# Heads stage of a four-layer graph network: row operations on VectorE, the norm on ScalarE, eight buffers

**Profile.** How to read it: one execution, slowest core, us unless ns; L and a number is a source line. 1 busy time by engine, 2 the same in 40 slices (tenths; PEclk the granted TensorE clock), 3 DMA queues, 4 the chain that set the end, 5 groups by cost and what they waited for, 6 DMA issues and landing times. The chain is left out here.

```text
span 3867.4 us, 61950 instructions
## 1 busy us (share of the span) xinstructions
PE 3342.1 (86%) x15228; PEld 2503.0 (65%) x15228; DVE 2606.6 (67%) x5789; ACT 1348.5 (35%) x3065; POOL 2115.8 (55%) x2380
## 2 busy tenths in 40 slices
PE   6999999939999799999677997677796769985998
PEld 4888888826666577777424886666585237751776
DVE  5333333339999599999814998677444668853898
ACT  0111111118999466666433111222112212221222
POOL 1111111156666499998744774777675657755332
PEclk9999999969999899999888998666798989998999
DMA  3333333355555344444386775677453879978898
GB/s 114 118 115 116 117 116 116 115 163 152 164 161 152 117 144 145 145 142 144 126 276 229 219 217 172 195 220 218 132 169 90 295 270 308 310 274 308 279 299 263
DMA packets 400003, 717.73 MB, mean 186 GB/s; under 512 B 101230, under 2 KB 103837, under 8 KB 399774
## 3 DMA queue, kind: packets, MB, share of 16 engines
q1 hardware_dynamic: 333610, 524.76, 41.8%
q0 software_dynamic: 66288, 191.78, 16.4%
HBM read 421.49 MB, written 294.76 MB: 185 GB/s over the span
## 5 line engine op out<-in xcount | busy, mean ns | idle before, releaser
L445 DVE TENSOR_TENSOR sort_res<-sort_p_out,sort_bias 128x512 f32<-128x512 f32 x158 | 109.3, 692 | 391.4 <-PE sort_p_out L242 391.4
L242 PE MATMUL sort_p_out<-sort_w_lo,sort_xT_hi 128*128 128x512 f32 x948 | 371.6, 392 | 0.0
L242 PE MATMUL sort_p_out<-sort_w_hi,sort_xT_hi 128*128 128x512 f32 x948 | 371.2, 392 | 0.0
L548 POOL CAST sort_pos_i<-sort_rank 125x1 int32 (+1 forms) x80 | 16.9, 212 | 571.6 <-DVE sort_rank L434 514.8
L242 PE MATMUL sort_p_out<-sort_w_hi,sort_xT_lo 128*128 128x512 f32 x948 | 271.7, 408 | 0.0
L242 PEld LDWEIGHTS sort_p_out<-sort_w_lo,sort_xT_hi 128*128 128x128 f32 x948 | 178.6, 188 | 40.6
L242 PEld LDWEIGHTS sort_p_out<-sort_w_hi,sort_xT_hi 128*128 128x128 f32 x948 | 178.5, 188 | 39.9
L520 ACT COPY sort_res<-sort_p_out 128x512 f32<-128x512 f32 x79 | 46.5, 588 | 416.3 <-PE sort_p_out L242 416.3
L242 PEld LDWEIGHTS sort_p_out<-sort_w_hi,sort_xT_lo 128*128 128x128 f32 x948 | 166.5, 189 | 26.4
L927 DVE COPY sums_res<-sums_p_sum 128x512 f32<-128x512 f32 x158 | 108.1, 690 | 89.1 <-DMA sums<-sums_res 66.9
L1908 POOL TENSOR_TENSOR heads_yt<-heads_yt,heads_xt 128x512 f32<-128x512 f32 x79 | 118.1, 1496 | 57.2 <-DVE heads_yt L1943 57.2
(11 more groups left out here) (468 smaller groups left out, 10800.7 us busy)
## 6 DMA issues: line engine op xcount, KB each, us to landing
sums<-sums_res SPq DMA_DIRECT2D x237, 256.0 KB, 4.5
from_src<-sort_res SPq DMA_DIRECT2D x79, 256.0 KB, 2.0
from_dst<-sort_res SPq DMA_DIRECT2D x79, 256.0 KB, 2.6
from_x<-sort_res SPq DMA_DIRECT2D x79, 256.0 KB, 2.0
sums<-messages_res SPq DMA_DIRECT2D x79, 256.0 KB, 2.1
update_fx<-from_x SPq DMA_DIRECT2D x79, 256.0 KB, 2.6
x<-update_res SPq DMA_DIRECT2D x79, 256.0 KB, 4.0
conv_xt<-x SPq DMA_DIRECT2D x79, 256.0 KB, 2.9
```

The lines of the kernel that those rows point to most:

```text
L242: ins = nc.tensor.matmul(out, x_half[:, i, :], w_half[:, j, :], start=n == 0, stop=n == len(products) - 1)
L445: nc.vector.tensor_tensor(res[n][s % 2][:, :], p_out[n][:, :], bias[n][:, :], ALU.add)\
```

**Old kernel.**

- time, median of 3: 3867.59 us
- the profiled execution, its span: 3869.06 us, 3867.4 us
- busy over the span: PE, DVE, ACT, POOL: 86%, 67%, 35%, 55%
- heads stage, first load issue of y to last multiply by the scale row: 2401.1 to 2724.4 us
- stretch of 2440 to 2700 us (260 us): busy PE, DVE, ACT, POOL: 197.9, 187.0, 74.2, 184.3 us
- the same stretch: granted TensorE clock, DMA busy share, rate: 0.67, 0.76, 219 GB/s
- the same stretch, tiles (multiplies by the scale row): 66
- ScalarE per tile there: copy of the transpose, Ln, Exp: 0.572, 0.295, 0.203 us

**Reference program.**

```python
# end of layer 1: batch norm over all nodes of (conv_out + h_attn + h)
_batchnorm(z, g, b) = (z - mean(z, 0)) * rsqrt(var(z, 0) + EPS) * g + b
x2 = _layernorm(x1 + _L1_gnn_ref(x1, ...), axis=-1)      # row by row, eps 1e-5
# start of layer 2, for each of the 8 heads h
Wx = x2 @ Ws[h] + Wb[h]                                   # 512 -> 64
s  = Wx[v_tgt] @ a_w[h, :64] + Wx[v_src] @ a_w[h, 64:] + a_b[h]
```

**Modification.** The sum of y and x leaves GpSimd, which now runs nothing in this stage, and becomes three VectorE operations in one round. The last operation of the norm (subtract the mean, times the inverse root) leaves VectorE for a ScalarE activation with a scale and a bias, the bias being made by a 128x1 VectorE operation a round earlier. Input buffers go from 4 to 8 each, the norm's small buffers from 2 to 4, the unroll from 4 to 8, and the store of x2 comes a round earlier in SP's program.

```diff
--- before.py
+++ after.py
@@ -1847,19 +1847,19 @@
         scale, shift, tmp = st.sb("scale", [P, KC]), st.sb("shift", [P, KC]), st.sb("tmp", [P, KC])
         diag = st.sb("diag", [P, 2, KC, P])
         scale_row, shift_row = st.sb("scale_row", [P, D]), st.sb("shift_row", [P, D])
-        xt, yt = st.slots(st.sb, "xt", 4, [P, D]), st.slots(st.sb, "yt", 4, [P, D])
+        xt, yt = st.slots(st.sb, "xt", 8, [P, D]), st.slots(st.sb, "yt", 8, [P, D])
         res, xT = st.slots(st.sb, "res", 2, [P, D]), Halves(st, "xT", [P, KC, P], 1)
         xf, xf_made = st.slots(st.sb, "xf", 2, [P, KC, P]), st.sem("xf_made")
         out, out_uv = st.sb("out", [P, D]), st.slots(st.sb, "out_uv", 2, [P, 2 * HEADS])
         p_row, p_out = st.slots(st.ps, "p_row", 2), st.ps("p_out")
         p_turn, p_uv = st.slots(st.ps, "p_turn", 2), st.slots(st.ps, "p_uv", 2)
         weights, moments, step, prep, spread = (st.sem(n) for n in ("weights", "moments", "step", "prep", "spread"))
-        x_in, y_in = st.slots(st.sem, "x_in", 4), st.slots(st.sem, "y_in", 4)
+        x_in, y_in = st.slots(st.sem, "x_in", 8), st.slots(st.sem, "y_in", 8)
         x_stored, uv_stored, out_stored = (st.slots(st.sem, "x_stored", 2), st.slots(st.sem, "uv_stored", 2),
                                            st.sem("out_stored"))
         scaled, shifted, summed, turned, product, out_made, uv_product, uv_made = (
             st.sem(n) for n in ("scaled", "shifted", "summed", "turned", "product", "out_made", "uv_product", "uv_made"))
-        norm = LayerNorm(nc, st, c, "norm")
+        norm = LayerNorm(nc, st, c, "norm", 4)
 
         with nc.Block() as block:
             @block.sync
@@ -1870,9 +1870,9 @@
                     .then_inc(weights, 16)
 
                 def load(t, s):
-                    wait(sp, summed, t - 3)
+                    wait(sp, summed, t - 7)
                     sp.dma_start(xt[s][:, :], rows(x1, t)).then_inc(x_in[s], 16)
-                    wait(sp, norm.made, t - 3)
+                    wait(sp, norm.made, t - 7)
                     sp.dma_start(yt[s][:, :], rows(y, t)).then_inc(y_in[s], 16)
 
                 def store_x(t, s):
@@ -1884,30 +1884,15 @@
                     sp.dma_start(rows(uv, t), out_uv[s % 2][:, :]).then_inc(uv_stored[s % 2], 16)
 
                 def store_out(t, s):
-                    if s == 0:
+                    if s % 4 == 0:
                         wait(sp, out_made, t + 4)
                         sp.dma_start(rows(wx, t), out[:, :]).then_inc(out_stored, 16)
 
-                over_tiles(sp, NT, 4, (0, load), (4, store_x), (6, store_uv), (7, store_out))
+                over_tiles(sp, NT, 8, (0, load), (3, store_x), (6, store_uv), (7, store_out))
                 for stored in (x_stored, uv_stored):
                     for s in range(2):
                         sp.wait_ge(stored[s], 16 * len(range(s, NT, 2)))
                 sp.wait_ge(out_stored, 16 * len(range(0, NT, 4)))
-
-            @block.gpsimd
-            def _(pool):
-                pool.wait_ge(prep, 3)
-
-                def shift(t, s):
-                    wait(pool, x_in[s], landed(t, s, 4))
-                    nc.gpsimd.tensor_tensor(xt[s][:, :], xt[s][:, :], shift_row[:, :], ALU.add).then_inc(shifted, 1)
-
-                def add(t, s):
-                    wait(pool, scaled, t + 1)
-                    wait(pool, shifted, t + 1)
-                    nc.gpsimd.tensor_tensor(yt[s][:, :], yt[s][:, :], xt[s][:, :], ALU.add).then_inc(summed, 1)
-
-                over_tiles(pool, NT, 4, (0, shift), (1, add))
 
             @block.vector
             def _(dve):
@@ -1933,23 +1918,27 @@
                 dve.wait_ge(prep, 3)
 
                 def rest(t, s):
-                    if s == 0:
+                    if s % 4 == 0:
                         wait(dve, xT.hi_made, t + 4)
                         wait(dve, product, t)
                         rest_of_blocks(nc, xT.lo[0][:, :, :], p_turn[0], xT.hi[0][:, :, :]).then_inc(xT.made, 4)
 
                 def scale_y(t, s):
-                    wait(dve, y_in[s], landed(t, s, 4))
+                    wait(dve, y_in[s], landed(t, s, 8))
                     nc.vector.tensor_tensor(yt[s][:, :], yt[s][:, :], scale_row[:, :], ALU.mult).then_inc(scaled, 1)
+
+                def add_shift(t, s):
+                    wait(dve, x_in[s], landed(t, s, 8))
+                    nc.vector.tensor_tensor(xt[s][:, :], xt[s][:, :], shift_row[:, :], ALU.add).then_inc(shifted, 1)
+
+                def add(t, s):
+                    wait(dve, scaled, t + 1)
+                    wait(dve, shifted, t + 1)
+                    nc.vector.tensor_tensor(yt[s][:, :], yt[s][:, :], xt[s][:, :], ALU.add).then_inc(summed, 1)
 
                 def norm_sums(t, s):
                     wait(dve, summed, t + 1)
-                    norm.sums(dve, yt[s][:, :], t, s % 2)
-
-                def norm_scale(t, s):
-                    wait(dve, turned, t - 1)
-                    wait(dve, x_stored[s % 2], landed(t, s % 2, 2) - 16)
-                    norm.scale(dve, res[s % 2][:, :], yt[s][:, :], t, s % 2)
+                    norm.sums(dve, yt[s][:, :], t, s % 4)
 
                 def evacuate_uv(t, s):
                     wait(dve, uv_product, t + 1)
@@ -1958,13 +1947,13 @@
                         .then_inc(uv_made, 1)
 
                 def evacuate(t, s):
-                    if s == 0:
+                    if s % 4 == 0:
                         wait(dve, product, t + 4)
                         wait(dve, out_stored, 4 * t)
                         nc.vector.tensor_tensor(out[:, :], p_out[:, :], bias[:, :], ALU.add).then_inc(out_made, 4)
 
-                over_tiles(dve, NT, 4, (1, norm_sums), (0, scale_y), (2, norm_scale), (4, evacuate_uv), (5, evacuate),
-                           (3, rest))
+                over_tiles(dve, NT, 8, (5, evacuate_uv), (6, evacuate), (0, add_shift), (0, scale_y),
+                           (1, lambda t, s: norm.scale_on_act(dve, t, s % 4)), (0, add), (0, norm_sums), (3, rest))
 
             @block.scalar
             def _(act):
@@ -1973,16 +1962,21 @@
                 act.wait_ge(step, 1)
                 nc.scalar.activation(tmp[:, :], tmp[:, :], ACT.Exp, scale=-0.5).then_inc(step, 1)
 
+                def norm_scale(t, s):
+                    wait(act, turned, t - 1)
+                    wait(act, x_stored[s % 2], landed(t, s % 2, 2) - 16)
+                    norm.finish_on_act(act, res[s % 2][:, :], yt[s][:, :], t, s % 4)
+
                 def copy_turned(t, s):
                     wait(act, turned, t + 1)
                     wait(act, uv_product, t - 1)
                     nc.scalar.copy(xf[s % 2][:, :, :], p_turn[s % 2][:, :].rearrange("p (k m) -> p k m", k=KC))\
                         .then_inc(xf_made, 1)
-                    if s == 0:
+                    if s % 4 == 0:
                         wait(act, product, t)
                         copy_blocks(nc, xT.hi[0][:, :, :], p_turn[0]).then_inc(xT.hi_made, 4)
 
-                over_tiles(act, NT, 4, (1, lambda t, s: norm.root(act, t, s % 2)), (3, copy_turned))
+                over_tiles(act, NT, 8, (1, lambda t, s: norm.root(act, t, s % 4)), (3, copy_turned), (2, norm_scale))
 
             @block.tensor
             def _(pe):
@@ -1997,7 +1991,7 @@
                 def turn(t, s):
                     wait(pe, norm.made, t + 1)
                     wait(pe, xf_made, t - 1)
-                    if s == 2:
+                    if s % 4 == 2:
                         wait(pe, xT.made, t + 2)
                     turn_blocks(nc, c, p_turn[s % 2], res[s % 2]).then_inc(turned, 1)
 
@@ -2010,12 +2004,12 @@
                     ins.then_inc(uv_product, 1)
 
                 def multiply(t, s):
-                    if s == 0:
+                    if s % 4 == 0:
                         wait(pe, xT.made, t + 4)
                         wait(pe, out_made, t)
                         multiply_halves(nc, p_out[:, :], xT, 0, range(KC), w_halves, range(KC)).then_inc(product, 4)
 
-                over_tiles(pe, NT, 4, (3, turn), (4, multiply_uv), (4, multiply))
+                over_tiles(pe, NT, 8, (3, turn), (4, multiply_uv), (4, multiply))
 
 
 class TurnedWeights:
```

**Forecast.** The prediction took VectorE's bound of 3.3 us a tile, alone saving 79 x 0.6 = 47 us (3820 us). Expecting part kept back, it put the tile at 3.55 us: 79 x 0.37 = 29 us saved, 3839 us, range 3818 to 3868 us.

**Outcome.** New time over old: 0.9974, so close to no change.

The changed kernel took 3859.75 us (median of 12 runs) against 3869.23 us for the kernel before (12 runs): a ratio of 0.9974, 95% interval 0.9965 to 0.9983. That is 10.1 us, with an interval of 6.6 to 13.5 us, where 29 us were forecast. The profiled execution spans 3857.8 us.

A forecast was written before the change was run, and what follows sets the result against it.

The forecast's parts named there:

- a ring of hand-overs: Heads stage before: short hand-overs between VectorE, GpSimd and ScalarE set the pace, 3.92 us a tile, with no engine full.
- the multiply would fall back to 0.66 us: VectorE's multiply, stretched to a median of 1.13 us, returns to its undisturbed 0.66 us, giving back 0.45 us.
- the norm take 0.82 us on ScalarE: The norm's last step moves to ScalarE at 0.82 us; ScalarE at about 2.0 us is not the limit.
- VectorE's bound of 3.3 us a tile: VectorE's work of 3.17 us plus some 0.15 us of waits on its own results; alone it would give 3820 us.
- the sum: VectorE's work per tile: 2.83 us, less 0.45 and 0.59, plus two additions at 0.66 and a bias of 0.06: 3.17 us.
- What is kept back of it: Part of the 47 us saving VectorE alone would allow was expected lost in the heads stage, putting the tile at 3.55 us.
- The store ahead of the loads: In SP's queue, loads are issued only after the store behind ScalarE, and land 3.1 us later.
- TensorE's burst every fourth tile: TensorE, at 3.0 us per tile, delays the transposes by its burst, with them ScalarE, the store and the loads.
- The way to a slower kernel: Loads wait for ScalarE's norm four tiles earlier; 5.5 us landings give 4.4 us a tile, in half the rounds 3882 us.

**Why the prediction was wrong in size.**

The forecast was 3839 us, range 3818 to 3868 us; 3859.75 us lies in the range, but the saving was 10.1 us where 29 us were forecast. Below, "of 260" is the stretch from 2440 to 2700 us of a profile, in the middle of the stage, in which the changed kernel works about 69.5 tiles. "A tile" is the time from the first to the last multiply by the scale row, divided by 78: 3.92 us before, 3.74 us after, 3.55 us in the forecast. Those 0.19 us a tile are 15 of the 19 us that were missing.

The main cause of the measured outcome: the change cleared the stage of its hand-overs with GpSimd, but left two waits in lists that an engine works in order, and they took most of the gain. The transfer queue stands 99.8 us of 260 in front of the store of x2 until ScalarE's norm is done, with the loads behind it. VectorE begins each round by taking out the uv product, which TensorE has often not finished. VectorE waited 15.1 us of 260 for loads and 9.0 us for the uv product. With the three stores a round later and the uv product taken out in the middle of the round, and no work less, the kernel took 3837.2 us, 0.9918 of before, and a tile fell from 3.74 to 3.40 us. Either edit alone left the tile at 3.67 to 3.69 us, because the other wait filled the room.

Point by point:

- That a ring of hand-overs, not a full engine, set the pace before: no run speaks against it, and none breaks the ring alone. With eight buffers alone the kernel before took 3865.1 us (0.9985), and GpSimd's wait moved from loads (27.5 to 10.7 us of 260) to VectorE's multiply (47.5 to 62.7 us).
- That the multiply would fall back to 0.66 us and the norm take 0.82 us on ScalarE: nearly, 0.69 and 0.82 us. In the trace of before, a multiply that started at 2508.32 us, while a GpSimd addition ran until 2509.38, took 1.61 us, ending 0.55 us behind it, and the VectorE statistics of one input took at most 0.70 us throughout. The Trainium skill, SBUF — State Buffer, section "SBUF: two separate sides", says that a VectorE operation with two SBUF inputs and a GpSimd operation that reads SBUF hold a shared port pair in turn, for the whole instruction. By that rule, the trace agrees.
- VectorE's bound of 3.3 us a tile: borne out. Busy time was 3.28 us a tile where the sum had 3.17: the additions lasted 0.69 and not 0.66 us and the bias operation 0.15 and not 0.06, though the next operation starts while they still run. With both waits relieved the tile was 3.40 us, and VectorE waited 8.0 us of the 240 us from 2440 to 2680 for other engines and transfers, 0.11 us a tile. That leaves 3.29. Of the saving that the bound allows, the run with both edits had 40 us by the tile (78 x 0.52) and 31.7 us by its time.
- What is kept back of it, put at 0.25 us to reach 3.55 us a tile: this is the term that failed. It came out at 3.74 - 3.3 = 0.44 us. The store ahead of the loads was named in the prediction, and it is real (15.1 / 69.5 = 0.22 us a tile of waiting for loads). What was left out of the sum is the uv product. VectorE's wait for it stood in the profile of before, of 260:

```profile
DVE heads_out_uv L1957 <- PE heads_p_uv L2008: 27.6, 17, 2.4
```

  The change moved its removal to the head of VectorE's round, where VectorE still idles 10.4 us in front of it, 0.15 us a tile. The Trainium skill, Perfetto Trace Analysis, section "Optimization Strategy", says to look for the gaps on the engine to be sped up and for the semaphore that each waits on. The trace agrees with that advice: the gap of 9.0 us for the uv product is the one that the sum lacked.
- That TensorE's burst every fourth tile would delay the transposes, with them ScalarE, the store and the loads: this path is in the trace. ScalarE's copy of the transposes waited 40.2 us of 260 for TensorE, and the transfer queue stood still for 3.0 to 5.2 us 17 times, about once in four tiles as the bursts come. What the prediction did not have is the second path from the same burst. Each of VectorE's 10 waits for the uv product ended 1.3 to 1.6 us after one. Neither path is forced on the stage: TensorE was busy 216 us of 260 in the fastest run and 210 us in the changed kernel, at a granted clock of 0.75 and 0.68. The places of the stores and of one small operation in their lists decide whether VectorE waits.
- The way to a slower kernel (landings of 5.5 us on the ring) did not come: the loads of y landed in 3.5 us as a median, 5.4 us at the most.
- Where the gain came from: eight buffers alone gave 5.8 us (interval 1.9 to 9.3) of the change's 10.1 us (6.6 to 13.5). As waits here hide each other, such shares need not add up. The change also issues the store of x2 a round earlier, and with that store put back the ratio to before was 0.9956 (interval 0.9940 to 0.9973) and a tile 3.66 us. With the shift row's addition put back on GpSimd the kernel took 3860.5 us (0.9971), as fast as the changed one, though VectorE was busy 200 us of 260 instead of 228. So that part of moving the work neither gained nor cost. What the last addition and the norm on ScalarE brought was not tried.

One thing stays open. Of the 14 us that the tiles gained (305.5 to 291.7 us for 78), 1.8 us went at the two ends of the stage. By the profiles the stage lost 12.0 us and, with both edits, 38.4 us, while the times say 10.1 and 31.7 us (interval 26 to 38). Behind the stage the profile of before needs 1126.4 us and those of the changed kernel and the six variants 1129.2 to 1135.0 us, also the variant that changes nothing but buffers. Whether that is one low reading of before or something that a changed stage leaves behind can't be told from one profile of each.

**What to carry to other kernels.**

In a list that an engine or a queue works in order, place each operation by how late its input may be, not by where it belongs logically: an operation that waits for another engine goes behind work that is ready, and a store that waits for a result goes behind the loads of the next rounds, or far enough back.

Before crediting a change with an engine's freed time, add up every wait of the engine that will be the bound, small instructions too. Two waits in one round can hide each other, so try the two cures together before giving either up: here they gave 0.07 and 0.05 us a tile alone, and 0.34 us together.

**What the runs showed of the hardware.**

- TensorE's granted clock was higher with the same instructions per tile where the tiles came closer together. Over 2440 to 2680 us the kernel with all stores a round later had a mean clock of 0.70 and TensorE busy 194.5 us for 65.4 tiles, 2.97 us each. With the uv product taken out in the middle of the round besides, it was 0.75 and 199.6 us for 70.6 tiles, 2.83 us each. Both means lie between the engine's two levels: in either run a 128x512 matmul lasts 628 ns at the lower one (1.2 GHz) and about 390 ns at the upper one (2.4 GHz). Which of the two, clock or pace, led the other is not shown.
- The length of a VectorE operation in the profile is not what it adds to a round, since the next one starts before it ends. In the fastest run:

```profile
2568.47 0.68 DVE L1928 TENSOR_TENSOR heads_yt<-heads_yt,heads_scale_row 128x512 f32<-128x512 f32 x1
2569.07 0.17 DVE L1946 TENSOR_TENSOR heads_out_uv<-heads_p_uv,heads_bias_uv 128x16 f32<-128x16 f32 x1
2569.16 0.15 DVE L1045 SCALAR_TENSOR_TENSOR heads_norm_shift<-heads_norm_moments,heads_norm_inv 128x1 f32<-128x1 f32 x1
2569.22 0.68 DVE L1937 TENSOR_TENSOR heads_yt<-heads_yt,heads_xt 128x512 f32<-128x512 f32 x1
```

  The 128x512 multiply lasts 0.68 us and the next operation starts 0.60 us after it. The 128x16 addition lasts 0.17 us and adds 0.09, the 128x1 bias lasts 0.15 us and adds 0.06. The Trainium skill, Perfetto Trace Analysis, section "Optimizing Scalar/DVE Operations", gives VectorE an overhead of about 60 ns per instruction on SBUF and 125 ns on PSUM, and a profiled latency of about twice that, of which the second half overlaps the next instruction. By that, estimates from the page are 60 ns of 120 for the bias in SBUF and 125 ns of 250 for the addition out of PSUM. The trace agrees on the overlap and on the 60 ns of the bias; the addition is shorter than the estimate, 0.09 us of 0.17, and the measurement decides.
